# Experts' weights split in pieces of 1024 columns, the first matrix inside the layer norm, the second in the gate stage

**Profiler page.** How to read it: one execution, slowest core, us unless ns; L and a number is a source line. 1 busy time by engine, 2 the same in 40 slices (tenths; PEclk the granted TensorE clock), 3 DMA queues, 4 the chain that set the end, 5 groups by cost and what they waited for, 6 DMA issues and landing times. The chain is left out here.

```text
span 2285.4 us, 41658 instructions
## 1 busy us (share of the span) xinstructions
PE 1999.0 (87%) x14076; PEld 1258.4 (55%) x14076; DVE 1700.1 (74%) x4337; ACT 1304.6 (57%) x2668; POOL 978.6 (43%) x879
## 2 busy tenths in 40 slices
PE   6968988867999998859999968989988799899886
PEld 3313333336777776337777726656565566556544
DVE  3659999947888886648888756675676866866766
ACT  4954444435666665315444536685776466857765
POOL 0459999930000001524444414454353454544534
PEclk9979999978999999869999989999999899999999
DMA  1024232212121111451220021101100011011000
GB/s 65 14 66 146 75 137 85 74 74 77 47 65 38 38 38 71 120 168 43 57 57 27 12 79 35 36 2 36 29 8 29 10 36 36 2 36 36 2 1 37
DMA packets 44529, 116.70 MB, mean 51 GB/s; under 512 B 5416, under 2 KB 14400, under 8 KB 41856
## 3 DMA queue, kind: packets, MB, share of 16 engines
q1 hardware_dynamic: 44320, 114.06, 16.3%
HBM read 82.71 MB, written 16.12 MB: 43 GB/s over the span
## 5 line engine op out<-in xcount | busy, mean ns | idle before, releaser
L552 DVE TENSOR_TENSOR_SCAN ms_st<-ms_ring,ms_inp 128x1024 f32<-128x1024 f32 x128 | 286.1, 2278 | 3.3 <-ACT ms_ring L508 1.1
L593 PE MATMUL ms_p_y<-ms_st,k_consts 128*128 128x512 f32 x512 | 251.2, 614 | 33.3 <-DVE ms_st L552 32.8
L1753 ACT ACTIVATE at_sqq<-at_sqk,at_nb,at_rnq 128x128 f32<-128x128 f32 x512 | 245.8, 482 | 17.6 <-DVE at_nb L1860 15.1
L830 ACT ACTIVATE mo_hid<-mo_p_up,b_gw 128x512 f32<-128x512 f32 x256 | 169.6, 692 | 131.0 <-PE mo_p_up L94 130.2
L1819 DVE SCALAR_TENSOR_TENSOR at_oT<-at_bank,d_dv,d_tables 128x512 f32<-128x512 f32 x256 | 180.7, 747 | 82.4 <-ACT at_sqq L1713 43.3
L508 ACT ACTIVATE ms_ring<-a_delta 128x1024 f32<-128x1024 f32 x128 | 131.5, 1028 | 170.0 <-DVE ms_st L552 170.0
L1941 POOL TENSOR_TENSOR at_sqq<-at_sqq,at_rs 128x256 f32<-128x256 f32 x256 | 162.2, 648 | 153.4 <-DVE at_rs L1868 151.3
L1314 ACT ACTIVATE ba_pT<-ba_p_t 128x512 f32<-128x512 f32 x240 | 133.2, 596 | 162.1 <-PE ba_p_t L1198 160.2
L1165 POOL TENSOR_SCALAR_AFFINE_SELECT ba_pT<-ba_pT 128x512 f32<-128x512 f32 x224 | 138.5, 636 | 169.0 <-ACT ba_pT L1314 167.7
L593 PEld LDWEIGHTS ms_p_y<-ms_st,k_consts 128*128 128x128 f32 x512 | 88.3, 189 | 194.0 <-DVE ms_st L552 124.0
L87 DVE TENSOR_TENSOR mo_hid_lo<-mo_hid,mo_hid_hi 128x512 fp32r<-128x512 f32 x256 | 173.5, 692 | 15.1 <-ACT mo_hid_hi L834 9.7
(11 more groups left out here) (262 smaller groups left out, 5189.1 us busy)
## 6 DMA issues: line engine op xcount, KB each, us to landing
a_h<-B_scratch SPq DMA_DIRECT2D x32, 512.0 KB
ms_B_rest<-B_scratch SPq DMA_DIRECT2D x32, 512.0 KB, 4.0
mo_wb<-w_scratch SPq DMA_DIRECT2D x8, 2048.0 KB
at_v_mid<-at_v SPq DMA_DIRECT2D x24, 512.0 KB, 4.4
qk_scratch<-rq_hi SPq DMA_DIRECT2D x32, 256.0 KB, 4.4
c_kst<-qk_scratch SPq DMA_DIRECT2D x16, 416.0 KB
c_qx<-qk_scratch SPq DMA_DIRECT2D x64, 104.0 KB
bw_w_full<-in_W SPq DMA_DIRECT2D x2, 2048.0 KB
```

Source lines behind the costliest of these rows:

```text
L552: nc.vector.tensor_tensor_scan(st[:, at % NT, :], ring[at % ND][:, :], inp[:, at % NI, :], 0.0, ALU.mult, ALU.add).then_inc(st_done, 1)
L593: last = nc.tensor.matmul(p_y[:, c, a, :], ident, st[:, at % NT, a * TILE:(a + 1) * TILE], start=False, stop=n == NS - 1)
L830: nc.scalar.activation(hid[:, i, :], p_up[:, i, :], ACT.Gelu_apprx_tanh, bias=bias).then_inc(gelu_done, 1)
L1753: nc.scalar.activation(pr[:, H % RP, c, :], ms[:, H % 2, c, :], ACT.Exp, bias=nb[:, H % 2, c:c + 1], scale=rnq[:, i, 4 * hf + c:4 * hf + c ...
```

**Timings so far.**

| what | us |
|---|---|
| time before, median of 3 runs (2283.33 to 2288.45) | 2285.75 |
| the profiled execution, its own time | 2287.19 |
| the profiled execution, span of its profile | 2285.4 |
| both weight transfers issued at | 468.8 and 469.3 |
| layer norm `ln2_`: first matmul to the end of the last scaling | 470.7 to 492.3 |
| gate stage: start of the casts to the issue of the store of its result | 493.1 to 522.6 |
| gate stage: 64 small matmuls of the logits, 8 tiles | 493.9 to 508.3 |
| MoE: first cast of its input | 526.1 |

**Computes.**

```python
def _L0_ffn_ref(inputs, Wg, bg, Wt, bt, W1, b1, W2, b2):
    x = inputs.reshape(-1, inputs.shape[-1])              # 4096 x 128
    gate = jax.nn.softmax(x @ Wg + bg, axis=-1)           # 8 experts
    thr = jax.nn.sigmoid(x @ Wt + bt) * 0.125
    adapted = gate - thr
    mask = (adapted >= 0).astype(x.dtype)
    w = adapted * mask
    s = jnp.sum(w, axis=-1, keepdims=True)
    s = jnp.where(s == 0, jnp.ones_like(s), s)
    w = w / s
    h = jax.nn.gelu(jnp.einsum('td,edf->etf', x, W1) + b1[:, None, :])   # W1: 8 x 128 x 512
    eo = jnp.einsum('etf,efd->etd', h, W2) + b2[:, None, :]              # W2: 8 x 512 x 128
    return jnp.einsum('te,etd->td', w, eo)
```

**Modification.** The layer norm takes an argument for the tile behind which its first piece is cast, and splits with GpSimd even when GpSimd has no other task there. Both matrices are given as four pieces of 128 x 1024. Those of the first matrix go to the layer norm `ln2_`, one behind each of its tiles 4 to 7; those of the second go to the gate stage. The first matrix's transfer gets a semaphore of its own, which the layer norm awaits ahead of its first piece; the gate stage awaits the second matrix and the bias alone.

```diff
@@ def layernorm
-              shifted=False):
+              shifted=False, first=2):
...
-                    if 0 <= t - 2 < len(split):
-                        if t == 2:
+                    if 0 <= t - first < len(split):
+                        if t == first:
                             dve.wait_ge(loaded, n_loads)
-                        upper(nc.vector, split[t - 2][1], split[t - 2][0]).then_inc(whi_done, 1)
-
-            if beside is not None:
+                        upper(nc.vector, split[t - first][1], split[t - first][0]).then_inc(whi_done, 1)
+
+            if beside is not None or split:
                 @block.gpsimd
                 def _(pool):
-                    beside(pool)
+                    if beside is not None:
+                        beside(pool)
                     for n, (full, hi, lo) in enumerate(split):
                         pool.wait_ge(whi_done, n + 1)
                         lower(nc.gpsimd, lo, full, hi).then_inc(wlo_done, 1)
@@ def build
-                        sp.dma_start(w1_full[:, :, :], d["W1"]).then_inc(moe_loaded, 16)
+                        sp.dma_start(w1_full[:, :, :], d["W1"]).then_inc(w1_loaded, 16)
...
-                layernorm(nc, "ln2_", x, h, center, mean, eps_col[:, :], mod0[:, 4, :], mod0[:, 3, :])
-                moe_gate(nc, "mg_", h, gw[:, 0:9], gw[:, 9:18], ident, w_dram,
-                         [tuple(a[:, :, :].rearrange("q a b -> q (a b)") for a in (w1_full, *w1)),
-                          tuple(a[:, :, :, :].rearrange("q a b c -> q (a b c)") for a in (w2_full, *w2))], moe_loaded, 48)
+                def quarters(*arrays):
+
+                    return [tuple(a[:, 2 * n:2 * n + 2].rearrange(f"q {names} -> q ({names})") for a in arrays)
+                            for n in range(4) for names in ("a b" if len(arrays[0].shape) == 3 else "a b c",)]
+
+                layernorm(nc, "ln2_", x, h, center, mean, eps_col[:, :], mod0[:, 4, :], mod0[:, 3, :], None,
+                          quarters(w1_full, *w1), w1_loaded, 16, first=4)
+                moe_gate(nc, "mg_", h, gw[:, 0:9], gw[:, 9:18], ident, w_dram, quarters(w2_full, *w2), moe_loaded, 32)
```

More of the change, by code:

```diff
@@ L2292, in build @@
             w_dram = nc.dram_tensor("w_scratch", [PAIRS, 64, P], F32, kind="Internal").ap()
+            w1_loaded = b.sem("w1_loaded")
             moe_loaded = b.sem("moe_loaded")
```

**Outcome.**

| | us, median | range, runs | the kernel before on the same chip |
|---|---|---|---|
| the changed kernel | 2298.98 | 2295.70 to 2300.34, 6 | 2286.31, 6 runs |

A forecast was written before the change was run, and what follows sets the result against it. It took the layer norm and the gate stage as each bound by its last engine at a barrier, weights not awaited. 9.4 us lost minus 6.2 gained made 3.2 us slower: 2289.0 us, range 2283.8 to 2294.5.

The forecast's parts named there:

- lose 9.4 us: Layer norm `ln2_`: its block ends with GpSimd, at 3.5 us a tile, at 501.7 instead of 492.3 us.
- the sum: Whole kernel: 9.4 us lost in the layer norm minus 6.2 gained in the gate stage, 3.2 us slower.
- the gate stage's gain of 6.2 us: Gate stage: 5.9 us from VectorE's subtraction no longer held by GpSimd, about 0.3 us from shorter casts.
- give 5.9 us back: Gate stage: GpSimd is done about 11.5 us in, before VectorE's subtraction has its turn at 16 us.
- bring 0.3 us: Gate stage: the shorter casts gain only about 0.3 us, since TensorE paces the gate's loop.
- its slow side: Gate stage: GpSimd may slip between the four casts and hold the gate's loop up some 6 us: 2295 us.
- nothing outside the two stages' own work would move: Rest of the kernel: the sum counted only the layer norm's 9.4 us and the gate stage's 6.2.

**Why the prediction was wrong.**

The forecast was 2289.0 us, 3.2 more than before, in a range up to 2294.5; measured were 12.7 us more. The direction was right, the size was not.

**The main cause of the measured time is that the layer norm now ends with GpSimd, and that mechanism was right.** The forecast said that the block would end with GpSimd, whose pieces alternate with VectorE's scaling at 3.5 us a tile, and would lose 9.4 us. In the profile the layer norm's end lags by 9.48 us more than the scan ahead of it, but the near match is in part luck: 0.75 us of that arise at the first matmuls, ahead of any piece, at a lower granted clock, and a kernel whose layer norm was left alone lost 0.7 there too. The pieces themselves cost 8.7 us, at 3.3 us a tile. With the first matrix's split taken out of the layer norm and the rest of the change kept, the ratio to the kernel before fell from 1.0058 to 1.0011 (1.0001 to 1.0020), some 10.7 us. With the pieces two tiles earlier the stretch was 3.2 us shorter, and still 3.3 us a piece: GpSimd's subtraction and VectorE's scaling and casts exclude each other. The scaling took 2.08 us beside a piece and 0.55 alone, while the product with an operand in PSUM took 0.68 either way. The Trainium skill, in SBUF — State Buffer, section Who interferes with whom, has the two engines share a pair of ports: a VectorE instruction in a two-port mode, which `cast` and `tensor_scalar` can enter, contends for the pair with GpSimd, and the one that starts first keeps it for its whole instruction. By the same section a VectorE instruction with at most one SBUF input, outside these modes, doesn't contend. The trace agrees with both, by the scaling's 2.08 us and the product's 0.68.

**The step that failed in the sum: the gate stage's gain of 6.2 us was 3.5.** Two claims stood in it. One was that VectorE's subtraction, which was held until GpSimd ended, would be free of it and give 5.9 us back. That was right: it took 6.30 us before and 0.43 after. The other was that four casts of 0.7 us are shorter than two of 2.29 and bring 0.3 us. That was wrong: GpSimd's first piece was released while casts were still queued, and got between them. The four took 6.82 us together, and the logits' loop started 2.3 us later in the stage than before instead of earlier. With GpSimd waiting for all four, they took 2.50 us and 2.8 us came back, so the stage then gained 6.4 us over the kernel before. The forecast had named this hold-up as its slow side, at 6 us, and left it out of the sum; it cost 2.7 us of the forecast gain.

**The other step that failed: that nothing outside the two stages' own work would move.** The sum had no term for it. In the profiles 7.9 us arise there, 0.75 of them at the layer norm's first matmuls as told above, against 5.2 in the two stages' work (8.7 less 3.5). These are sums over one execution of each kernel.

- At the start of the banded attention a cast of 0.23 us took 3.55, since GpSimd's memset now started 0.04 us ahead of it and not 0.25 behind. The lag grew by 3.6 us there. Two memsets of one column more on GpSimd, put into the kernel before 500 us earlier, turned the same order. With a wait that restores the order the cast took 0.23 us again. The net price over the whole kernel isn't resolved: the kernel before with the order turned stood at 1.0008 (0.9995 to 1.0021).
- At the MoE's start 1.8 us were lost. It stands in the profiles of all four kernels that split in the layer norm (1.8 to 2.0 us), and not in those of the three others beside the kernel before (0.1 to 0.4 us). The granted clock stood at its lower level of 1.2 GHz when the MoE began, before and after. In the kernel before it rose to 2.4 GHz 6 to 7 us in and stayed there. In the changed one it rose after 4 to 5; TensorE came to the bias product early, waited 1.2 us for its transfer, and then the clock fell back for some 3 us. Windows of the changed kernel (the third number from the right is the granted clock):

```profile
542.00:544.00 2.00, 1.00 (x5) 0.48 (x3) 1.97 (x5) 2.00 (x5) 0.00 (x0) 1.00 1.00 308
544.00:546.00 2.00, 1.83 (x5) 0.96 (x6) 1.75 (x4) 0.99 (x2) 0.00 (x0) 1.00 1.05 408
546.00:548.00 2.00, 2.00 (x6) 1.59 (x5) 0.00 (x0) 0.00 (x0) 0.00 (x0) 0.50 1.04 371
```

At about the same distance from the MoE's start the kernel before had the clock at 1.00:

```profile
536.00:538.00 2.00, 2.00 (x7) 1.06 (x7) 1.97 (x4) 1.58 (x3) 0.00 (x0) 1.00 1.05 407
538.00:540.00 2.00, 2.00 (x10) 1.59 (x10) 0.42 (x2) 0.00 (x0) 0.00 (x0) 1.00 0.99 365
```

  Why the clock falls then was not tested.
- At the program's start, ahead of anything changed, the profile lags by 2.2 us. The first six matmuls took 5.46 us against 4.37. The rows give a granted clock of 1.00 there for both, but the matmuls' pace doesn't fit it: one of 128x512 each 0.85 us, which in the layer norm `ln2_` is their pace at a granted clock of 0.50, and one each 0.43 us only from 21.1 us on before and from 23.8 on in the changed kernel. So the pace doubled 2.7 us later. The lag is 1.45 us behind that, and the rest comes at the next long row of matmuls, where the clock rose some 5.6 us after their start instead of 4.1. The changed kernel and its four variants lag ahead of the layer norm by 1.3 to 2.2 us and the two variants of the kernel before by 0.1 and 0.3, one profile each. Why the rise comes later is open.

```profile
17.70 4.37 PE L174 MATMUL ln_cen<-k_x,k_consts 128*128 128x512 f32 x6 [4.24 <-PEq L2208]
...
17.70 5.46 PE L174 MATMUL ln_cen<-k_x,k_consts 128*128 128x512 f32 x6 [4.24 <-PEq L2209]
```

**The range failed with the second of these steps.** With the gate stage's 2.7 us alone the sum would have been 2291.7, inside it.

**What to carry to other kernels.**

Work moved to an idle engine inside a barriered block isn't hidden if that block then ends with it: compare what the new block waits for with what the old one waited for, here some 9 us for 3.5. Where VectorE and GpSimd take turns at SBUF, let GpSimd go only behind the last of a row of short VectorE instructions; here one wait for the last cast brought 2.8 us back in the trace. And a change to one engine's program can turn a close race at a barrier far away: where a long GpSimd instruction and a short VectorE one start together, fix the order if the trace shows that it matters, and measure what the wait itself costs.

**What the runs showed of the hardware.**

- A waiting GpSimd instruction gets between VectorE's queued casts: of the gate stage's four casts of 0.69 us two took about 2.85, in each of the four kernels in which GpSimd was let go behind the first cast.
- A memset on GpSimd, which reads nothing, holds up a cast on VectorE: 3.55 us instead of 0.23, until the memset of 3.5 us has ended.
- Two instructions more on GpSimd, with a small tile for them, moved its start behind a barrier 500 us later by 0.3 us against VectorE's, from 0.25 behind to 0.04 ahead.
- The granted clock's course at the MoE's start differs between kernels whose MoE is the same: in the changed kernel it rose 2 us earlier than before, then fell back for 3 us, and the first weighted product came 1.8 us later.
